# First key weights landed and split in four pieces; value-weight split and two masks moved behind the first scores

## The chip, the cores and the metric

One Trainium2 chip, eight cores. Each core runs the same program on one of eight batch entries, and the cores exchange nothing; they share the chip's memory. The metric is the device time of the slowest core in microseconds (us). Each core has a matrix engine (PE), a vector engine (DVE), a scalar engine (ACT), a general engine (POOL) and a queue engine (SP) that issues most transfers. Each engine runs its own list of instructions in order, and the lists are tied to one another by semaphores.

## The reference

Four cross-attention blocks stand in a row, all with the same context `ctx` (375 rows of 512 numbers for a core) and a running `x` (112 rows of 512). Only the first one matters for this change:

```
h = concatenate([ctx, x])                 # 487 rows; 488 columns in the kernel, one of them padding
q = x @ q_w + q_b;   k, v = split of (h @ kv_w + kv_b)    # 16 heads of 32
attn = softmax(where(mask, q k^T / 32, -inf));  y = attn @ v
y = y @ out_w + out_b + x;  y = rmsnorm(y)
x = gelu(y @ mlp_w1 + b1) @ mlp_w2 + b2 + x
```

L0 and L3 have this form with an integer mask (`mask_i`), L1 has two attentions of 16 wide heads with a bias row and no mask, L2 has one attention with a boolean mask (`mask_b`). All is float32.

## The kernel before

**The precision scheme.** A product that must keep float32 accuracy is made of three matmuls of rounded operands (`mm3`, L544 to L546): high x high, high x low, low x high. So each weight unit (a 512x512 block, 1 MB) that is used so is *split*: ACT writes the rounded high part (`hi_of`, L725), then DVE the remainder (`lo_of`, L865). Both go into `wsp`; the landed unit lies in `raw`. The context is split in the same way. The query weights and the first MLP weights are used unsplit.

**The plan.** A single list, `PLAN`, made by `make_plan`, orders everything. Each engine walks the whole list and issues its own part of each item. So the order of two items in the list is their order on every engine that has a part in both. The items that matter here are:

- `("split", unit, piece)`: ACT's high part, DVE's low part of one piece. ACT waits until the piece has landed, DVE until ACT has finished it.
- `("keys", 0, c)`: for c = 0 to 3, twelve matmuls of 488 columns on PE (four blocks k of the contraction, three matmuls each), then ACT's high part (L726) and DVE's low part (L866) of the result. Below they are called K0 to K3.
- `("scores", 0, 0, part)`: the six matmuls of two heads (L602), then DVE's mask-and-minimum for each of the two (L934). Below S0 and S1.
- `("exps", ...)`: ACT's exponentials (L784). `("other queries", 0)`: three pairs of DVE instructions on the query chunks 1 to 3 (L919, L865). `("norm", ...)`: DVE's reciprocal and scaling of two heads (L942, L946).
- `("values", 0, t)`: for t = 0 to 3, twelve matmuls of 512 columns on PE, then one ACT copy. Below V0 to V3. Block k of a `values` item waits for piece k // 2 of the value weights.
- `("masks",)`: three DVE instructions, two of which make the two masks and one the rows for L1. `("resid", 0)`: one DVE addition (L963).
- `("turn", 0, 0, 0)`: the first transposes (L619), with which the attention proper goes on.

Keys and values share two accumulation banks in turn, so the values item after K3 but one, V1, may start only when DVE has read K3.

**Landing.** SP issues the transfers in the order in which the plan first names the units: the query weights, the context, the first key weights `("k", 0)`, then five small inputs, then the first value weights `("v", 0)` and the rest. A unit is two transfers of 512 KB, each with a semaphore of its own. There are twelve slots; from the twelfth unit on SP waits until a slot's old unit has been read.

Of the kernel before, what the change touches and what calls it, by code (L numbers as in the profile page):

```python
# [29 lines left out]
KC = D // P  # L30
# [4 lines left out]
WT = KC * GF  # L35
# [45 lines left out]
for _n, _k in VECTORS:  # L81
    COL[_n] = NV
    NV += _k


def make_plan():
# [13 lines left out]
    def put(*items):  # L100
        plan.extend(items)
# [4 lines left out]
    def split(unit, pieces=(0, 1)):  # L106
        put(*[("split", unit, i) for i in pieces])
# [89 lines left out]

    split(("ctx", 0))
    put(("x_split", 0))
    split(("k", 0))  # L200
    put(("prepare",), ("query", 0))
    put(("keys", 0, 0), ("masks",), ("keys", 0, 1))
    split(("v", 0))
    first = first_scores(0)
    put(*first[:2], ("keys", 0, 2), *first[2:], ("keys", 0, 3), ("resid", 0), ("values", 0, 0), ("values", 0, 1))
    split(("k", 1))
    put(("values", 0, 2), ("values", 0, 3))
    wide_attention(0, [(1, c) for c in range(GC)], [both(("o", 0)), both(("v", 1))], [("values", 1, 0)], [("values", 1, 1)])
# [21 lines left out]
    first = first_scores(10)  # L230
# [23 lines left out]

READS = ("keys", "values", "query", "out", "fc1", "fc2")

UNITS, SPLITS, LAST_READ = [], [], {}
for _item in PLAN:
    _u = _item[1] if _item[0] in ("split", "load") else unit_of(_item) if _item[0] in READS else None
    if _u is not None and _u not in UNITS:  # L260
        UNITS.append(_u)
    if _item[0] == "split" and _u not in SPLITS:
        SPLITS.append(_u)
    if _item[0] in READS:
        LAST_READ[_u] = _item
# [55 lines left out]
HOME, HIGH = place_units()  # L321
ARRIVAL, _count = {}, [0] * SLOTS
for _u in UNITS:
    _count[HOME[_u][0]] += 1
    ARRIVAL[_u] = _count[HOME[_u][0]]


# [31 lines left out]
def program(nc, ctx_d, xt_d, x_d, w_d, vec_d, rows_d, value_rows_d, mask_int_d, mask_bool_d, out_d):  # L359
    with ExitStack() as st:  # L360
# [3 lines left out]
        def sem(name):  # L364
            return st.enter_context(nc.semaphore(name))
# [38 lines left out]
        vec_in, xt_in, x_in, mask_i_in, mask_b_in, rows_in = (  # L404
            sem(n + "_in") for n in ("vectors", "x_t", "x", "mask_int", "mask_bool", "value_rows"))
        brow_in = [sem(f"bias_row_in{i}") for i in range(2)]
        vrow_in = [sem(f"value_bias_in{i}") for i in range(2)]
        out_done = sem("out_stored")
        const = sem("constants")
# [13 lines left out]

        def in_raw(unit, piece):

            return raw_in[HOME[unit][0]][piece], 16 * ARRIVAL[unit]

        def raw_of(unit):
# [5 lines left out]
        def slot_free(old):  # L434
            return read_done(LAST_READ[old]) if LAST_READ[old] else split_done(old)

        def split_done(unit, piece=1):

            return w_split, 2 * SPLITS.index(unit) + piece + 1

        def read_done(item):

# [39 lines left out]
        @block.sync  # L482
        def _(sp):
            for unit in UNITS:
                slot, old = HOME[unit]
                if old is not None:
                    sp.wait_ge(*slot_free(old))
                for piece, arrived in enumerate(raw_in[slot]):
                    if unit[0] == "ctx":
                        ks = slice(2 * piece, 2 * piece + 2)  # L490
                        rows = raw_of(unit)[:, 0:KC * LP].rearrange("p (k t) -> p k t", k=KC)
                        sp.dma_start(rows[:, ks, 0:LC], ctx_d[:, ks, :]).then_inc(arrived, 16)
                        continue
                    half = slice(piece * WT // 2, (piece + 1) * WT // 2)
                    sp.dma_start(raw_of(unit)[:, half], w_d[WEIGHTS.index(unit)][:, half]).then_inc(arrived, 16)
                if unit == ("k", 0):

                    sp.dma_start(mask_i[0:LQ, 0:LC].bitcast(I32), mask_int_d.broadcast_to([LQ, LC])).then_inc(mask_i_in, 16)
                    sp.dma_start(x[0:LQ, :], x_d).then_inc(x_in, 16)
                    sp.dma_start(prob[0:LQ, 7, :].bitcast(U8)[:, 0:LC], mask_bool_d.broadcast_to([LQ, LC])).then_inc(mask_b_in, 16)  # L500
                    sp.dma_start(value_rows[0:8, 0, :], value_rows_d[0]).then_inc(rows_in, 16)
                    sp.dma_start(value_rows[0:8, 1, :], value_rows_d[1]).then_inc(rows_in, 16)
            sp.wait_ge(added, len(ADDS))
            sp.dma_start(out_d, x[0:LQ, :]).then_inc(out_done, 16)
            sp.wait_ge(out_done, 16)
# [35 lines left out]
        def _(pe):  # L541
# [11 lines left out]
            def keys(item, g, c):  # L553
                L, w = OF[g], [split_of(("k", g), s).rearrange("p (k f) -> p k f", k=KC) for s in (HI, LO)]
                if L.kind == "latent":
                    pe.wait_ge(x_split, LAYERS.index(L) // 4 + 1)
                bank_free(kv_free, KV_USERS, item, 2)
                b = KV_B[KV_USERS.index(item) % 2]
                for k in range(KC):
                    pe.wait_ge(*split_done(("k", g), k // 2))  # L560
                    last = mm3(b[:, 0:L.cols], lambda s: w[s][:, k, c * P:(c + 1) * P], lambda s: ctx[:, s, k, 0:L.cols], k == 0, k == KC - 1)
                last.then_inc(k_mm, 1)

# [154 lines left out]
        def _(act):  # L718
# [8 lines left out]

            def split(item, unit, piece):
                act.wait_ge(*in_raw(unit, piece))
                half = slice(piece * WT // 2, (piece + 1) * WT // 2)  # L730
                if unit[0] == "ctx":
                    act.wait_ge(const, 5)
                    ks = slice(2 * piece, 2 * piece + 2)
                    hi_of(ctx[:, HI, ks, 0:LP], raw_of(unit)[:, 0:KC * LP].rearrange("p (k t) -> p k t", k=KC)[:, ks, :]).then_inc(w_hi, 1)
                    return
                if piece == 0 and HIGH[unit][1] is not None:
                    act.wait_ge(*slot_free(HIGH[unit][1]))
                hi_of(split_of(unit, HI)[:, half], raw_of(unit)[:, half]).then_inc(w_hi, 1)
# [93 lines left out]
            first = True  # L832
# [29 lines left out]
        def _(dve):  # L862
# [10 lines left out]
                    last = dve.tensor_scalar(vec[:, c:c + w], vec[:, c:c + w], -L.scale, None, ALU.mult)  # L873
                last.then_inc(prepared, 1)

            def prepare_masks(item):

                dve.wait_ge(mask_clear, 3)
                dve.wait_ge(mask_i_in, 16)
                dve.tensor_scalar(mask_i[0:LQ, 0:LC], mask_i[0:LQ, 0:LC].bitcast(I32), 0.0, MASKED, ALU.is_equal, ALU.mult).then_inc(masks, 1)  # L880
                dve.wait_ge(mask_b_in, 16)
                dve.tensor_scalar(mask_b[0:LQ, :], prob[0:LQ, 7, :].bitcast(U8)[:, 0:LC], 0.0, BIG, ALU.is_equal, ALU.mult).then_inc(masks, 1)

                dve.wait_ge(rows_in, 32)
                dve.tensor_tensor(vrow[:], value_rows[0:8, 0, :], value_rows[0:8, 1, :], ALU.subtract).then_inc(prepared, 1)
                dve.wait_ge(masks, 2)

            def split(item, unit, piece):
                n = 2 * SPLITS.index(unit) + piece + 1
                dve.wait_ge(w_hi, n)  # L890
                half = slice(piece * WT // 2, (piece + 1) * WT // 2)
                if unit[0] == "ctx":
                    ks = slice(2 * piece, 2 * piece + 2)
                    src = raw_of(unit)[:, 0:KC * LP].rearrange("p (k t) -> p k t", k=KC)[:, ks, :]
                    lo_of(ctx[:, LO, ks, 0:LP], src, ctx[:, HI, ks, 0:LP]).then_inc(w_split, 1)
                    return
                lo_of(split_of(unit, LO)[:, half], raw_of(unit)[:, half], split_of(unit, HI)[:, half]).then_inc(w_split, 1)
# [127 lines left out]
            for item in PLAN:  # L1025
                if item[0] == "split":
                    split(item, *item[1:])
                elif item[0] == "prepare":
                    prepare(item)
                elif item[0] == "masks":  # L1030
                    prepare_masks(item)
                elif item[0] == "x_split":
                    x_split_lo(item, *item[1:])
                elif item[0] == "keys":
                    keys(item, *item[1:])
                elif item[0] == "query":
                    queries(item, item[1], [0])
                elif item[0] == "other queries":
                    queries(item, item[1], [1, 2, 3])
                elif item[0] == "scores":  # L1040
                    scores(item, *item[1:])
                elif item[0] == "norm":
                    norm(item, *item[1:])
                elif item[0] == "attended":
                    attended(item, *item[1:])
                elif item[0] == "resid":
                    resid(item, *item[1:])
                elif item[0] == "add":
                    add(item, *item[1:])
                elif item[0] == "layernorm":  # L1050
                    layernorm(item, *item[1:])
                elif item[0] == "turn_h":
                    turn_h(item, *item[1:])
                elif item[0] == "fc1":
                    fc1(item, *item[1:])
# [79 lines left out]
```

## Time and profile before

| | us |
|---|---|
| device time, median of 3 runs | 551.43 (550.58 to 551.54) |
| the profiled execution, device time | 549.31 |
| its span on the slowest core (core 5) | 547.5 |
| spans of the eight cores | 543.8 to 547.5 |
| PE busy on core 5 | 502.3 (92% of the span) |
| DVE busy | 309.8 (57%) |
| ACT busy | 294.4 (54%) |

The span runs from the first to the last instruction of a core; the device time holds 1.8 us around it. PE's busy share is high all through except at the start, where the weights have to land, and at short waits. A busy PE may be a slow one: the clock that it is granted is at times half of the full one.

### The profile page before, as it was taken

What the parts mean: (1) busy time and instruction counts of PE and PEld (TensorE: products, weight loads), DVE (VectorE), ACT (ScalarE), POOL (GpSimd) and SP (SyncE); (2) the same over time, 40 slices, a digit from 0 to 9 for tenths busy, and PEclk for the clock granted to TensorE, in tenths of its full rate; (3) what the DMA queues carried; (4) which work ended last, traced back from release to release, by engine and by line L of the source; (5) the groups of instructions that cost most, each with busy time, mean ns of one, the idle gap of its engine ahead of it and who ended that gap; (6) DMA issues with size and microseconds to landing.
All of it is one profiled execution on the core that took longest, in us unless ns stands there. A gap on an engine that the chain in (4) does not pass through costs nothing.

```text
span 547.5 us, 8826 instructions; the slowest of 8 cores (543.8 to 547.5 us)
## 1 busy us (share of the span) xinstructions
PE 502.3 (92%) x3224; PEld 427.6 (78%) x3224; DVE 309.8 (57%) x681; ACT 294.4 (54%) x634; POOL 14.5 (3%) x33
## 2 busy tenths in 40 slices
PE   3799998989989999999999999898988998988697
PEld 3577777868879899888999999787756887755595
DVE  2656823765565657744656567376455374575263
ACT  2447734664565656735565556365365464466261
POOL 0000000010000000010000000000000100000000
PEclk9989898999999999999999999999769998978799
DMA  8997037991511909380544539589920189620000
GB/s 242 280 315 237 0 127 224 255 304 49 181 51 22 280 7 269 117 248 1 148 159 133 176 103 280 172 210 332 239 82 2 43 261 299 203 75 1 2 1 18
DMA packets 24281, 84.19 MB, mean 154 GB/s; under 512 B 3088, under 2 KB 3968, under 8 KB 24240
## 3 DMA queue, kind: packets, MB, share of 16 engines
q1 hardware_dynamic: 22976, 81.17, 48.6%
q0 software_dynamic: 976, 2.08, 1.9%
q8 instruction: 28, 0.46, 0.4%
q10 hardware_dynamic: 288, 0.37, 0.2%
q14 instruction: 13, 0.11, 0.1%
HBM read 83.37 MB, written 0.23 MB: 153 GB/s over the span
## 4 chain that ended last, share of the span: by engine, by line
PE 60%; issue 26%; DVE 5%; ACT 5%; DMA 2%; SPq 1%; POOL 0%; POOLq 0%
PE bank L544 12%; PE bank L546 12%; PE bank L545 11%; PE bank L675 9%; PE bank L586 5%; PE bank L602 4%; PE bank L619 3%; PE bank L632 3%; DVE wsp L865 2%; DMA raw<-weights 2%; ACT prob L784 1%; ACT wsp L725 1%; ACT L721 1%; PE bank L640 1%; DVE prob L934 1%
## 5 line engine op out<-in xcount | busy, mean ns | idle before, releaser
L865 DVE TENSOR_TENSOR wsp<-raw,wsp 128x1024 fp32r<-128x1024 f32 x98 | 117.3, 1223 | 36.1 <-ACT wsp L725 35.9
L725 ACT ACTIVATE wsp<-raw 128x1024 fp32r<-128x1024 f32 x98 | 100.2, 1056 | 15.1 <-PE bank L546 12.7
L544 PE MATMUL bank<-ctx,wsp 128*128 128x376 f32 (+1 forms) x176 | 65.2, 370 | 2.6 <-DVE wsp L865 2.6
L675 PEld LDWEIGHTS bank<-hT,raw 128*128 128x128 f32 x512 | 63.3, 204 | 4.6 <-issue 3.7
L675 PE MATMUL bank<-hT,raw 128*128 128x112 f32 x512 | 63.7, 288 | 3.1 <-ACT hT L726 3.1
L545 PE MATMUL bank<-ctx,wsp 128*128 128x376 f32 (+1 forms) x176 | 61.5, 349 | 0.0
L546 PE MATMUL bank<-ctx,wsp 128*128 128x376 f32 (+1 forms) x176 | 61.4, 349 | 0.0
L544 PE MATMUL bank<-wsp,ctx 128*128 128x512 f32 (+3 forms) x140 | 57.6, 412 | 0.2 <-DVE wsp L865 0.2
L586 PE MATMUL bank<-hT,raw 128*128 128x112 f32 x352 | 46.8, 297 | 10.9 <-DMA hT<-x_t 8.2
L546 PE MATMUL bank<-wsp,ctx 128*128 128x512 f32 (+3 forms) x140 | 55.7, 398 | 0.0
L545 PE MATMUL bank<-wsp,ctx 128*128 128x512 f32 (+3 forms) x140 | 55.6, 397 | 0.0
L586 PEld LDWEIGHTS bank<-hT,raw 128*128 128x128 f32 x352 | 45.3, 212 | 11.8 <-issue 11.1
L602 PE MATMUL bank<-K,Q 32*112 32x488 f32 (+2 forms) x240 | 49.6, 397 | 3.3 <-DVE low L934 2.5
L725 ACT ACTIVATE V<-bank 128x512 f32<-128x512 f32 (+3 forms) x35 | 21.0, 599 | 58.8 <-PE bank L546 58.8
L619 PE MATMUL bank<-ident,prob 112*128 112x112 f32 (+3 forms) x272 | 40.2, 281 | 8.7 <-DVE prob L946 8.5
L619 PEld LDWEIGHTS bank<-ident,prob 112*128 112x128 f32 (+3 forms) x272 | 32.2, 153 | 17.0 <-issue 13.4
L602 PEld LDWEIGHTS bank<-K,Q 32*112 32x112 f32 (+1 forms) x240 | 29.2, 183 | 13.9 <-issue 6.2
L544 PEld LDWEIGHTS bank<-ctx,wsp 128*128 128x128 f32 x176 | 33.7, 192 | 6.9 <-issue 5.1
L784 ACT ACTIVATE prob<-prob,low 112x488 f32<-112x488 f32 (+1 forms) x48 | 31.7, 664 | 8.8 <-DVE low L934 8.8
L827 ACT ACTIVATE prob<-bank,vec 128x112 f32<-128x112 f32 x64 | 17.5, 361 | 33.1 <-PE bank L675 33.1
L546 PEld LDWEIGHTS bank<-ctx,wsp 128*128 128x128 f32 x176 | 34.0, 193 | 1.2
L866 DVE SCALAR_TENSOR_TENSOR K<-bank,vec,K 128x375 fp32r<-128x375 f32 (+2 forms) x44 | 27.5, 625 | 13.2 <-ACT K L726 13.2
(88 smaller groups left out, 734.6 us busy)
## 6 DMA issues: line engine op xcount, KB each, us to landing
raw<-weights SPq DMA_DIRECT2D x152, 512.0 KB, 7.7
brow<-bias_rows POOLq DMA_DIRECT2D x9, 224.0 KB, 7.6
raw<-ctx_t SPq DMA_DIRECT2D x2, 375.0 KB, 9.1
hT<-x_t ACTq DMA_DIRECT2D x1, 224.0 KB, 7.3
x<-x_rows SPq DMA_DIRECT2D x1, 224.0 KB, 13.0
out<-x SPq DMA_DIRECT2D x1, 224.0 KB, 2.4
mask_i<-mask_int SPq DMA_DIRECT2D x1, 164.1 KB, 12.3
vec<-vectors ACTq DMA_DIRECT2D x1, 138.0 KB, 8.4
```

The costliest lines, as they stand in the source:

```text
L544: pe.matmul(out, lhs(HI), rhs(HI), start=start, stop=False)
L545: pe.matmul(out, lhs(HI), rhs(LO), start=False, stop=False)
L546: return pe.matmul(out, lhs(LO), rhs(HI), start=False, stop=stop)
L586: last = pe.matmul(half_bank((T_B, Q_B), c), w[:, k, c * P:(c + 1) * P], hT[:, k, :], start=k == H_ORDER[0], stop=k == H_ORDER[-1])
L602: last = pe.matmul(S_B[S_USERS.index(user) % 2][0:LQ, 0:L.cols], Q[r, a, c * LQ:(c + 1) * LQ], K[r, slot, b, 0:L.cols], start=(a, b) == (H ...
L619: last = pe.transpose(b[0:m, n * LQ:(n + 1) * LQ], prob[0:LQ, score_row(g, SCORE[g, c] + j), t0:t0 + m], ident[0:LQ, 0:LQ])
L675: last = pe.matmul(b[:, c * LQ:(c + 1) * LQ], w[:, k, c * P:(c + 1) * P], hT[:, k, :], start=k == H_ORDER[0], stop=k == H_ORDER[-1])
L725: return act.activation(dst, src, ACT.Copy, scale=scale)
L784: act.activation(row, src, ACT.Exp, bias=low[0:LQ, n % 8:n % 8 + 1], scale=-1.0, accum_out=den[0:LQ, n % 8:n % 8 + 1]).then_inc(s_exp, 1)
L827: last = act.activation(gelu[:, u % 2, c * LQ:(c + 1) * LQ], b[:, c * LQ:(c + 1) * LQ], function, bias=vec[:, at:at + 1])
L865: return dve.tensor_tensor(dst, src, hi.bitcast(F32), ALU.subtract)
L866: return dve.scalar_tensor_tensor(dst, src, bias, hi.bitcast(F32), ALU.add, ALU.subtract)
```

## The change

Four things change. The first key weights land in four transfers of 256 KB instead of two of 512 KB, each with its own semaphore, and ACT and DVE split them in four pieces; each of K0's four blocks k waits for its own piece. The split of the value weights, which stood ahead of S0, goes behind S1 (piece 0) and behind K3 (piece 1). The item with the two masks is divided: the integer mask stays, the boolean mask and the L1 rows go behind piece 1. `("resid", 0)` goes behind V1. The slots that the planner gives to the units are the same as before, and so is everything from the split of `("k", 1)` on.

```
+def pieces_of(unit):
+    return 4 if unit == ("k", 0) else 2
...
     split(("ctx", 0))
     put(("x_split", 0))
-    split(("k", 0))
+    split(("k", 0), range(pieces_of(("k", 0))))
     put(("prepare",), ("query", 0))
-    put(("keys", 0, 0), ("masks",), ("keys", 0, 1))
-    split(("v", 0))
+    put(("keys", 0, 0), ("mask",), ("keys", 0, 1))
     first = first_scores(0)
-    put(*first[:2], ("keys", 0, 2), *first[2:], ("keys", 0, 3), ("resid", 0), ("values", 0, 0), ("values", 0, 1))
+    put(*first[:2], ("keys", 0, 2), *first[2:4])
+    split(("v", 0), (0,))
+    put(*first[4:], ("keys", 0, 3))
+    split(("v", 0), (1,))
+    put(("other masks",), ("values", 0, 0), ("values", 0, 1), ("resid", 0))
     split(("k", 1))
...
+        first_k_in = [sem(f"first_keys_in{i}") for i in range(4)]
...
-                    half = slice(piece * WT // 2, (piece + 1) * WT // 2)
+                    half = part_of(unit, piece)
                     sp.dma_start(raw_of(unit)[:, half], w_d[WEIGHTS.index(unit)][:, half]).then_inc(arrived, 16)
...
-                    pe.wait_ge(*split_done(("k", g), k // 2))
+                    pe.wait_ge(*split_done(("k", g), k * pieces_of(("k", g)) // KC))
```

`first_scores(0)` is S0, its exponentials, S1, its exponentials, the other queries, and two norms, in this order; `first[:2]`, `first[2:4]` and `first[4:]` are these three groups.

On DVE, before, from the low part of K0 to the first other query. The two `wsp` rows of one shape are the value weights' pieces; `bank0` and `bank1` are the keys' banks, `bank2` and `bank3` those of the scores:

```order
L866 SCALAR_TENSOR_TENSOR K<-bank0,vec,K 128x488
L880 TENSOR_SCALAR mask_i<-mask_i 112x375
L882 TENSOR_SCALAR mask_b<-prob 112x375
L885 TENSOR_TENSOR vrow<-prob 8x512
L866 SCALAR_TENSOR_TENSOR K<-bank1,vec,K 128x488
L865 TENSOR_TENSOR wsp_49<-raw,wsp_49 128x1024 x2
L934 ISA prob,low<-bank2,mask_i 112x488
L934 ISA low 112x1
L934 ISA prob,low<-bank3,mask_i 112x488
L934 ISA low 112x1
L866 SCALAR_TENSOR_TENSOR K<-bank0,vec,K 128x488
```

On DVE, in the changed kernel, from the last other query to the residual: the second `wsp` row is the value weights' piece 1, and the one `K` row is the low part of K3.

```order
L881 TENSOR_TENSOR Q<-prob,Q 128x112
L962 RECIPROCAL rden<-den 112x2
L966 TENSOR_SCALAR prob<-prob,rden 112x488 x2
L962 RECIPROCAL rden<-den 112x2
L966 TENSOR_SCALAR prob<-prob,rden 112x488 x2
L882 SCALAR_TENSOR_TENSOR K<-bank1,vec,K 128x488
L881 TENSOR_TENSOR wsp_49<-raw,wsp_49 128x1024
L902 TENSOR_SCALAR mask_b<-prob 112x375
L905 TENSOR_TENSOR vrow<-prob 8x512
L983 TENSOR_TENSOR xb<-x,brow 112x512
```

The pair of `wsp` rows has left its place between K1 and the scores of S0. Piece 1 now stands behind both norms and K3; piece 0 (not in these rows) stands between S1's scores and the other queries.

On ACT, before, from K0 to the first value copy. The `prob,den` rows are the exponentials of S0 and of S1:

```order
L726 ACTIVATE K<-bank0,vec 128x488
L726 ACTIVATE K<-bank1,vec 128x488
L725 ACTIVATE wsp_49<-raw 128x1024 x2
L784 ACTIVATE prob,den<-prob,low 112x488 x2
L726 ACTIVATE K<-bank0,vec 128x488
L784 ACTIVATE prob,den<-prob,low 112x488 x2
L726 ACTIVATE K<-bank1,vec 128x488
L725 ACTIVATE V<-bank0 128x512
```

On ACT, in the changed kernel, the same stretch:

```order
L742 ACTIVATE K<-bank0,vec 128x488
L742 ACTIVATE K<-bank1,vec 128x488
L800 ACTIVATE prob,den<-prob,low 112x488 x2
L742 ACTIVATE K<-bank0,vec 128x488
L800 ACTIVATE prob,den<-prob,low 112x488 x2
L741 ACTIVATE wsp_49<-raw 128x1024
L742 ACTIVATE K<-bank1,vec 128x488
L741 ACTIVATE wsp_49<-raw 128x1024
L741 ACTIVATE V<-bank0 128x512
```

Piece 0 of the value weights has moved behind S1's exponentials, piece 1 behind K3.

## Rows read from the trace of the kernel before

**Rows 1.** The page, busy time: engine, us (share of the span), instructions.

```profile
PE 502.3 (92%) x3224; PEld 427.6 (78%) x3224; DVE 309.8 (57%) x681; ACT 294.4 (54%) x634; POOL 14.5 (3%) x33
```

**Rows 2.** Chain that ended last, 0 to 60 us: start, us, what.

```profile
4.08 12.32 DMA raw<-weights
```

**Rows 3.** Timeline of SP, core 5: start, us, instruction; the first key weights' issues.

```profile
3.11 1.73 SPq L495 DMA_DIRECT2D raw<-weights  x2
```

**Rows 4.** Timeline of ACT, core 5, 12 to 30 us.

```profile
16.43 1.06 ACT L725 ACTIVATE wsp<-raw 128x1024 fp32r<-128x1024 f32 x1 [0.94 <-DMA raw<-weights]
...
23.08 0.67 ACT L726 ACTIVATE K<-bank,vec 128x488 fp32r<-128x488 f32 x1 [1.91 <-PE bank L546]
...
27.71 0.70 ACT L784 ACTIVATE prob<-prob,low 112x488 f32<-112x488 f32 x1 [2.07 <-DVE low L934]
...
29.09 0.65 ACT L726 ACTIVATE K<-bank,vec 128x488 fp32r<-128x488 f32 x1
```

**Rows 5.** Timeline of DVE, core 5, 12 to 36 us.

```profile
17.52 1.22 DVE L865 TENSOR_TENSOR wsp<-raw,wsp 128x1024 fp32r<-128x1024 f32 x1 [0.77 <-ACT wsp L725]
...
23.85 0.73 DVE L866 SCALAR_TENSOR_TENSOR K<-bank,vec,K 128x488 fp32r<-128x488 f32 x1 [0.81 <-ACT K L726]
24.73 2.36 DVE L865 TENSOR_TENSOR wsp<-raw,wsp 128x1024 fp32r<-128x1024 f32 x2 [0.15 <-ACT wsp L725]
27.01 0.66 DVE L934 CUSTOM_DVE_ANT_0 prob<-bank,mask_i 112x488 f32<-112x488 f32 x1
...
29.77 0.73 DVE L866 SCALAR_TENSOR_TENSOR K<-bank,vec,K 128x488 fp32r<-128x488 f32 x1 [1.51 <-ACT K L726]
30.41 0.66 DVE L934 CUSTOM_DVE_ANT_0 prob<-bank,mask_i 112x488 f32<-112x488 f32 x1
...
31.58 0.21 DVE L919 CAST Q<-prob 128x112 fp32r<-128x112 f32 x1
...
32.90 0.16 DVE L942 RECIPROCAL rden<-den 112x2 f32<-112x2 f32 x1
...
34.83 0.72 DVE L866 SCALAR_TENSOR_TENSOR K<-bank,vec,K 128x488 fp32r<-128x488 f32 x1
```

**Rows 6.** Timeline of PE, core 5, 18 to 30 us.

```profile
18.80 0.49 PE L544 MATMUL bank<-ctx,wsp 128*128 128x488 f32 x1 [0.34 <-DVE wsp L865]
...
20.24 0.38 PE L544 MATMUL bank<-ctx,wsp 128*128 128x488 f32 x1
...
22.97 0.93 PE L602 MATMUL bank<-K,Q 32*112 32x488 f32 x6
23.82 0.49 PE L544 MATMUL bank<-ctx,wsp 128*128 128x488 f32 x1
...
27.82 1.41 PE L602 MATMUL bank<-K,Q 32*112 32x488 f32 x6 [1.06 <-DVE low L934]
29.16 0.49 PE L544 MATMUL bank<-ctx,wsp 128*128 128x488 f32 x1
```

**Rows 7.** Timeline of ACT, core 0: the last piece of the first key weights.

```profile
17.42 1.06 ACT L725 ACTIVATE wsp<-raw 128x1024 fp32r<-128x1024 f32 x1 [1.16 <-DMA raw<-weights]
```

**Rows 8.** Timeline of PE, core 0: the first matmul of V1, and the first transposes.

```profile
36.61 0.50 PE L544 MATMUL bank<-wsp,ctx 128*128 128x512 f32 x1 [0.76 <-DVE K L866]
...
45.07 0.93 PE L619 MATMUL bank<-ident,prob 112*128 112x112 f32 x8
```

**Rows 9.** Timeline of PE, core 5: the first transposes.

```profile
44.61 0.93 PE L619 MATMUL bank<-ident,prob 112*128 112x112 f32 x8
```

**Rows 10.** Core 5, stretch of K3: length, busy us, granted clock, DMA share, GB/s.

```profile
29.16:33.40 4.24, 4.24 (x13) 3.52 (x13) 3.49 (x13) 2.06 (x6) 0.00 (x0) 0.60 0.99 326
```

**Rows 11.** Waits of SP over the span: engine line, releaser: us, times, longest.

```profile
SPq L495 <- PE bank L546: 165.9, 31, 36.3
```

**Rows 12.** Spans and mean granted clock of two cores.

```profile
core 0: 544.6 us, clock 0.966
core 5: 547.5 us, clock 0.956
```

More of the change, by code:

```diff
@@ L255 @@
 READS = ("keys", "values", "query", "out", "fc1", "fc2")
-UNITS, SPLITS, LAST_READ = [], [], {}
+UNITS, SPLITS, SPLIT_AT, LAST_READ = [], [], {}, {}
 for _item in PLAN:
@@ L262 @@
     if _item[0] == "split" and _u not in SPLITS:
+        SPLIT_AT[_u] = sum(pieces_of(u) for u in SPLITS)
         SPLITS.append(_u)
@@ L323 @@
 for _u in UNITS:
-    _count[HOME[_u][0]] += 1
+    _count[HOME[_u][0]] += _u != ("k", 0)
     ARRIVAL[_u] = _count[HOME[_u][0]]
@@ L424, in in_raw @@
         def in_raw(unit, piece):
+            if unit == ("k", 0):
+                return first_k_in[piece], 16
             return raw_in[HOME[unit][0]][piece], 16 * ARRIVAL[unit]
@@ L435, in slot_free, with split_done, part_of @@
             return read_done(LAST_READ[old]) if LAST_READ[old] else split_done(old)
-        def split_done(unit, piece=1):
-            return w_split, 2 * SPLITS.index(unit) + piece + 1
+        def split_done(unit, piece=None):
+            return w_split, SPLIT_AT[unit] + (pieces_of(unit) if piece is None else piece + 1)
+        def part_of(unit, piece):
+            width = WT // pieces_of(unit)
+            return slice(piece * width, (piece + 1) * width)
         def read_done(item):
@@ L487, in _ @@
                     sp.wait_ge(*slot_free(old))
-                for piece, arrived in enumerate(raw_in[slot]):
+                for piece, arrived in enumerate(first_k_in if unit == ("k", 0) else raw_in[slot]):
                     if unit[0] == "ctx":
@@ L729, in split @@
                 act.wait_ge(*in_raw(unit, piece))
-                half = slice(piece * WT // 2, (piece + 1) * WT // 2)
+                half = part_of(unit, piece)
                 if unit[0] == "ctx":
@@ L874, in prepare, with prepare_mask @@
                 last.then_inc(prepared, 1)
-            def prepare_masks(item):
+            def prepare_mask(item):
                 dve.wait_ge(mask_clear, 3)
@@ L880, in prepare_masks, with prepare_other_masks @@
                 dve.tensor_scalar(mask_i[0:LQ, 0:LC], mask_i[0:LQ, 0:LC].bitcast(I32), 0.0, MASKED, ALU.is_equal, ALU.mult).then_inc(masks, 1)
+                dve.wait_ge(masks, 1)
+            def prepare_other_masks(item):
                 dve.wait_ge(mask_b_in, 16)
@@ L886, in prepare_masks @@
                 dve.wait_ge(masks, 2)
+                dve.wait_ge(prepared, 2)
             def split(item, unit, piece):
-                n = 2 * SPLITS.index(unit) + piece + 1
-                dve.wait_ge(w_hi, n)
-                half = slice(piece * WT // 2, (piece + 1) * WT // 2)
+                dve.wait_ge(w_hi, SPLIT_AT[unit] + piece + 1)
+                half = part_of(unit, piece)
                 if unit[0] == "ctx":
@@ L1029, in _ @@
                     prepare(item)
-                elif item[0] == "masks":
-                    prepare_masks(item)
+                elif item[0] == "mask":
+                    prepare_mask(item)
+                elif item[0] == "other masks":
+                    prepare_other_masks(item)
                 elif item[0] == "x_split":
```

## The prediction

> **What bounds the kernel now.** I read the page first: PE is busy for 502.3 of 547.5 us [rows 1], so whatever moves PE's list early on tends to move the end. Then the chain of work that ended last, for the first 60 us: it begins with a landing of weights that is under way for 12.32 us [rows 2] and goes on through ACT and DVE to PE. So the start is bound by the landing of the first key weights, and this is the only long stretch of the chain in a transfer. Last the timelines of the engines from 12 to 45 us. Up to the first transposes PE has almost no idle time but three waits: 0.34 us for the second piece of the key weights before K0's last six matmuls, 1.06 us ahead of S1, and the change of stage behind it [rows 6]. The wait ahead of S1 is for a bank of scores, which DVE frees late because it splits the value weights first (24.73 to 27.01) and reads S0 after [rows 5].
>
> All is judged at one point: the start of the first transposes. It is 44.61 on core 5 [rows 9] and 45.07 on core 0 [rows 8]. Behind it the lists of all engines are those of before, and SP's long waits are for PE (165.9 us in 31 waits for the matmuls of L546 alone [rows 11]), so the later transfers move with PE. I carry a shift at this point to the end undiminished.
>
> **The change part by part.** All times are core 5's, the slowest core, if no other is named.
>
> *Four pieces.* The last byte of the key weights lands where it did, so ACT starts on the last piece at 16.43 as before [rows 4]. A quarter takes ACT between half of 1.06 and the 0.67 of a 488-column row [rows 4]: 0.60. It takes DVE between half of 1.22 and 0.73 [rows 5]: 0.67. DVE starts 1.09 after ACT's start of a 1.06 us piece, so 0.03 behind its end. The last split then runs from 17.06 to 17.73 instead of 17.52 to 18.74, and PE's last block starts 0.06 later, at 17.79 instead of 18.80: 1.01 us. Behind it stand three matmuls instead of six. Twelve matmuls and the start of S0 take 22.97 - 20.24 = 2.73, 0.22 for one [rows 6], so three fewer are worth 0.66. K1 starts at 18.57 instead of 20.24: a gain of 1.67. Two more issues on SP cost 1.73 us of SP's time, that of the two issues there are now [rows 3]; the small inputs and the value weights are issued that much later. As the transfers land up to 12 us after issue [rows 2], they wait in the engines' queues and not for SP, and I cost this at nothing. If that cover is gone it costs up to 1.73 us.
>
> The page "DMA: Bandwidth & Descriptors" of the Trainium skill, section "Bandwidth", tells to batch a transfer to 1 MiB or more, and its section "Anatomy of one DMA" puts 2.0 us of fixed cost on each. By that rule two more transfers in a row, each paid in full, would land the last piece about 4 us later instead of at the same time. The trace speaks for the same time, as 12.32 us of flight behind an issue of 0.9 us is time in a queue.
>
> *Up to S1.* S0 starts at 21.30, K2 at 22.15 [rows 6]. ACT reads K1 at 23.08 - 1.67 = 21.41 and DVE 0.77 later, at 22.18 [rows 4, 5]. Now DVE has no weights ahead of it. It starts on S0's scores 0.64 behind the K row (29.77 to 30.41), at 22.82 instead of 27.01 [rows 5]. The 1.06 us wait ahead of S1 is gone: S1 follows K2 at 22.15 + 2.83 = 24.98, and K3 starts at 25.83 instead of 29.16. Here PE is 3.3 us ahead. The two masks that move are hidden on both sides (K1's low part waited 0.81 for ACT behind them [rows 5]): nothing.
>
> *The value weights.* From here the order on ACT and DVE decides. ACT starts the exponentials of S0 at 22.82 + 0.70 = 23.52, K2 when PE is done, 23.08 - 20.24 = 2.84 plus 0.1 behind its start, at 25.09; DVE takes K2 at 25.83 and S1's scores at 26.47. ACT starts S1's exponentials at 27.17 and is through 1.38 later [rows 4], at 28.55. Only then comes piece 0 of the value weights. DVE, which has had nothing since 27.64, starts on it at 29.64. V0 may begin 1.28 later (17.52 to 18.80 [rows 5, 6]), at 30.92. K3 ended at 28.66, so PE waits 2.3 us.
>
> DVE then goes on without a gap: 1.14 for the piece (half of 24.73 to 27.01), 1.32 for the other queries (31.58 to 32.90), 1.93 for the norms (32.90 to 34.83), 0.64 for K3's low part. Piece 1 starts at 29.64 + 1.14 + 1.32 + 1.93 + 0.64 = 34.67 and V0's third block at 35.95. V0's first six matmuls are over at 32.4. So **PE waits another 3.5 us**, and this is the wait that ends last.
>
> Behind it stand 42 matmuls of V0 to V3. On core 0, 36 of them take 45.07 - 36.61 = 8.46 [rows 8], 0.235 each; 42 take 9.87. The transposes start at 45.82. **On core 5 that is 1.2 us later than 44.61.** It is so although core 5 had lost time at K3: the granted clock was 0.60 over its 4.24 us [rows 10], a loss of 0.40 x 4.24 = 1.7. On core 0, which kept the full clock there, V1 waited 0.76 for DVE to read K3 [rows 8], and the transposes stood at 17.42 + 27.65 [rows 7, 8]. The changed order gives 16.43 + 29.39, so core 0 loses 1.7. DVE's list was already almost the bound; the change puts a piece of weights that PE needs at once behind 3.25 us of work that PE needs much later. `resid` and the two masks come behind piece 1 and take nobody's time: DVE is next needed for the split of `("k", 1)`, behind V1.
>
> *The clock.* PE idles 2.3 and then 3.5 us, with 1.5 us of work between. Before, core 5 idled 1.06 us ahead of S1 and soon stood at the low one of the two levels, 1.2 GHz, for most of K3 [rows 6, 10]. With longer idle times close together I expect a low stretch on nearly every core, mostly over V0 and V1, where it counts. I price it by core 5's own, 1.7, and take 1.5, since its first part may fall into the wait.
>
> The page "TensorE: Matmul & The Clock Gate" of the Trainium skill, section "What's actually happening", says that the throttled state is the default and activity releases it. By that the low stretch moves here from K3 to the values; by the trace alone, where core 0 had much the same waits and none, it is only likely. With it the shift is 2.7, without it 1.2.
>
> **Sum.** +1.2 + 1.5 = +2.7 us for the slowest core: 549.31 becomes 552.0 for the profiled execution. That execution lies 2.1 under the median of the runs, 551.43, so the median becomes **554.1**.
>
> **The rivals.** A measurement of this kernel can tell about 0.2%, 1.1 us, from no change.
>
> - *No low stretch behind the wait*: +1.2 on core 5, 552.6. For it speaks core 0, which kept its clock through a wait. Against it, the idle time is several times as long. Chance 0.17, most of it slower by a hair.
> - *The shift is taken up later*, or the last quarter lands about a microsecond sooner than the half did: 551.4. Against it, SP's waits are for PE, and no byte is saved. Chance 0.10.
> - *Faster, by the clock of the slowest core.* The time is that of the core that the throttle treats worst. Core 5 had a mean clock of 0.956 and 547.5 us, core 0 0.966 and 544.6 [rows 12]. If the new timing gave the worst core the clock of core 0, and the values met no low stretch, it is +1.2 - 2.9 = -1.7: 549.7. It decides if the low stretches of the rest of the kernel cost the slowest core over 1.2 us less. Nothing in the change acts on them. Chance 0.08.
> - *Two costs more*: a second low stretch (2.7 + 1.5 = 4.2), or a landing later by SP's 1.73 us (4.4): 555.7. The queue speaks against the second, and the first needs both waits to be paid. Chance 0.15.
> - The forecast: 0.50.
>
> **How the numbers follow.** The range leaves out the faster rival and the ends of the last: 551.3 to 556.0. Slower takes the forecast, the last rival, and 0.12 of the first: 0.77. Within 0.2% are 0.05 of the first and the second: 0.15. Faster: 0.08.
>
> **What would show it.** In the changed profile K1 should start 1.7 us sooner, against the landing of the last piece, than it did, S0's scores on DVE some 4 us sooner, and PE should have no wait ahead of S1. V0 should show two waits for the `wsp` split, of about 2.3 and 3.5 us. The transposes should stand 29.4 us behind ACT's start on the last key piece, or about 31 with a low stretch. The prediction is wrong if V0's second wait is under 1.5 us, if the last quarter lands more than a microsecond earlier or later than the half did, or if the shift at the transposes is not found at the end.

## The result, and the profile after

The changed kernel takes 553.11 us against 551.26 (medians of 20 runs each): slower by 1.85 us, ratio 1.0034, 95% interval 1.0023 to 1.0045. In a second comparison on another chip it was 1.0031 (1.0016 to 1.0045). The forecast was 554.1 in a range of 551.3 to 556.0. The profiled execution took 552.55 us; its slowest core, core 7, has a span of 550.7 us. In some executions of either kernel the cores of a die ran at a much lower clock and took up to a tenth longer; all ratios leave these out, and so does every mean over executions below.

ACT's timeline on core 7: start, us, instruction. The last key piece, the exponentials of S0, and piece 0 of the value weights:

```profile
16.71 0.63 ACT L741 ACTIVATE wsp<-raw 128x512 fp32r<-128x512 f32 x1 [0.43 <-DMA raw<-weights]
...
23.88 0.70 ACT L800 ACTIVATE prob<-prob,low 112x488 f32<-112x488 f32 x1 [1.44 <-DVE low L954]
...
28.92 1.04 ACT L741 ACTIVATE wsp<-raw 128x1024 fp32r<-128x1024 f32 x1
```

DVE's timeline on the same core: last key piece, S0's first scores, then the value weights' two pieces with K3's row ahead of the second:

```profile
17.38 0.69 DVE L881 TENSOR_TENSOR wsp<-raw,wsp 128x512 fp32r<-128x512 f32 x1 [0.37 <-ACT wsp L741]
...
23.18 0.65 DVE L954 CUSTOM_DVE_ANT_0 prob<-bank,mask_i 112x488 f32<-112x488 f32 x1
...
29.99 1.22 DVE L881 TENSOR_TENSOR wsp<-raw,wsp 128x1024 fp32r<-128x1024 f32 x1 [1.91 <-ACT wsp L741]
31.13 0.21 DVE L939 CAST Q<-prob 128x112 fp32r<-128x112 f32 x1
...
32.45 0.16 DVE L962 RECIPROCAL rden<-den 112x2 f32<-112x2 f32 x1
...
34.38 0.72 DVE L882 SCALAR_TENSOR_TENSOR K<-bank,vec,K 128x488 fp32r<-128x488 f32 x1
35.02 1.22 DVE L881 TENSOR_TENSOR wsp<-raw,wsp 128x1024 fp32r<-128x1024 f32 x1
```

PE's timeline on the same core: K1's first matmul, S1, K3, V0's first and third block, the first transposes:

```profile
18.90 0.39 PE L560 MATMUL bank<-ctx,wsp 128*128 128x488 f32 x1
...
25.38 0.91 PE L618 MATMUL bank<-K,Q 32*112 32x488 f32 x6
26.23 0.49 PE L560 MATMUL bank<-ctx,wsp 128*128 128x488 f32 x1
...
31.36 0.47 PE L560 MATMUL bank<-wsp,ctx 128*128 128x512 f32 x1 [2.22 <-DVE wsp L881]
...
36.29 0.69 PE L560 MATMUL bank<-wsp,ctx 128*128 128x512 f32 x1 [3.30 <-DVE wsp L881]
...
47.71 0.93 PE L635 MATMUL bank<-ident,prob 112*128 112x112 f32 x8
```

The landing differs from core to core and from execution to execution (ACT starts on the last key piece at 15.59 to 19.08 before and at 16.48 to 18.73 after), so every place is counted from that start, called A. K1 stands at A + 2.19 where it stood at A + 3.81 [rows 4, 6]. S1 stands at A + 8.67 with no wait, where it waited 1.06 and stood at A + 11.39 [rows 6]. Then V0 shows the two waits, 2.22 and 3.30 us, both for `wsp` on DVE. DVE's own list between its two `wsp` rows has no gap: other queries, norms, K3. The transposes stand at A + 31.00, before at A + 28.18 on core 5 [rows 4, 9] and A + 27.65 on core 0 [rows 7, 8].

The granted clock in the stretch from 28 to 46 us, on core 7 and on core 1 (columns as in [rows 10]):

```profile
core 7: us, PE busy (x) PEld busy (x) DVE busy (x) ACT busy (x) POOL busy (x), PEclk, DMA share, GB/s
28.00:46.00 18.00, 12.48 (x47) 9.32 (x46) 9.79 (x22) 7.15 (x12) 0.00 (x0) 0.91 1.01 330
...
core 1: us, PE busy (x) PEld busy (x) DVE busy (x) ACT busy (x) POOL busy (x), PEclk, DMA share, GB/s
28.00:46.00 18.00, 13.22 (x42) 9.72 (x41) 8.63 (x21) 6.58 (x11) 0.00 (x0) 0.72 0.98 311
```

A mean of 0.91 is one stretch at the low level, 1.2 GHz; core 1's 0.72 is three times that loss. All eight cores have one at least, against four of eight before. Core 0's fell into the waits: its transposes stand at A + 29.40. Five cores stand at 30.96 to 31.00, cores 1 and 5 at 32.0 to 32.1. The mean of the eight is A + 31.06, before A + 28.29: **2.8 us later at the transposes, 1.85 at the end** (of the slowest core; the two profiled executions alone differ by 3.24, from 549.31 to 552.55, and the mean spans of their eight cores by 1.5, from 545.3 to 546.8).

The mean before holds something else. On its cores 3 and 4, PE ran a part of K0 at the low clock, and K1 stood at A + 4.78 and A + 5.64. This was so on 8 of the 40 cores of the five profiles with the key weights in two pieces, and on none of the 48 cores of the six with four pieces, where K1 stands at A + 2.35 at the latest.

### The profile page after: what moved, and what is told of

Read it like the earlier page. It is cut to its first block, busy times and chain, and to the rows that moved or that the text cites. A ratio compares the mean times of both kernels' runs of the same rounds, so it can differ in the third digit from the quotient of the medians.

```text
span 550.7 us, 8833 instructions; the slowest of 8 cores (544.6 to 550.7 us)
## 1 busy us (share of the span) xinstructions
PE 503.5 (91%) x3224; PEld 428.6 (78%) x3224; DVE 310.0 (56%) x683; ACT 294.6 (53%) x636; POOL 14.5 (3%) x33
## 4 chain that ended last, share of the span: by engine, by line
PE 57%; issue 26%; DVE 5%; ACT 5%; POOL 0%; POOLq 0%
PE bank L560 11%; PE bank L562 11%; PE bank L561 11%; PE bank L691 9%; PE bank L602 5%; PE bank L618 4%; PE bank L635 3%; PE bank L648 2%; DVE wsp L881 2%; ACT prob L800 1%; ACT L737 1%; ACT wsp L741 1%; PE bank L656 1%; DVE prob L966 1%; DVE prob L954 1%
## 5 line engine op out<-in xcount | busy, mean ns | idle before, releaser
L881 DVE TENSOR_TENSOR wsp<-raw,wsp 128x1024 fp32r<-128x1024 f32 (+1 forms) x100 | 117.7, 1201 | 38.1 <-ACT wsp L741 37.9
L741 ACT ACTIVATE wsp<-raw 128x1024 fp32r<-128x1024 f32 (+1 forms) x100 | 100.7, 1038 | 14.5 <-PE bank L562 12.6
L691 PEld LDWEIGHTS bank<-hT,raw 128*128 128x128 f32 x512 | 63.2, 204 | 4.6 <-issue 3.7
L691 PE MATMUL bank<-hT,raw 128*128 128x112 f32 x512 | 63.6, 287 | 3.0 <-ACT hT L742 3.0
L560 PE MATMUL bank<-ctx,wsp 128*128 128x376 f32 (+1 forms) x176 | 64.5, 367 | 0.0
L560 PE MATMUL bank<-wsp,ctx 128*128 128x512 f32 (+3 forms) x140 | 58.5, 418 | 5.7 <-DVE wsp L881 5.7
L561 PE MATMUL bank<-ctx,wsp 128*128 128x376 f32 (+1 forms) x176 | 60.8, 346 | 0.0
L562 PE MATMUL bank<-ctx,wsp 128*128 128x376 f32 (+1 forms) x176 | 60.8, 346 | 0.0
L602 PE MATMUL bank<-hT,raw 128*128 128x112 f32 x352 | 48.1, 302 | 11.2 <-DMA hT<-x_t 8.5
L561 PE MATMUL bank<-wsp,ctx 128*128 128x512 f32 (+3 forms) x140 | 56.3, 402 | 0.0
L562 PE MATMUL bank<-wsp,ctx 128*128 128x512 f32 (+3 forms) x140 | 56.2, 401 | 0.0
L602 PEld LDWEIGHTS bank<-hT,raw 128*128 128x128 f32 x352 | 46.6, 217 | 12.2 <-issue 11.4
L560 PEld LDWEIGHTS bank<-wsp,ctx 128*128 128x128 f32 (+3 forms) x140 | 26.6, 190 | 13.1 <-DVE wsp L881 4.4
L560 PEld LDWEIGHTS bank<-ctx,wsp 128*128 128x128 f32 x176 | 33.4, 190 | 3.9 <-issue 2.7
```

The source lines that it names most:

```text
L560: pe.matmul(out, lhs(HI), rhs(HI), start=start, stop=False)
L561: pe.matmul(out, lhs(HI), rhs(LO), start=False, stop=False)
L562: return pe.matmul(out, lhs(LO), rhs(HI), start=False, stop=stop)
L602: last = pe.matmul(half_bank((T_B, Q_B), c), w[:, k, c * P:(c + 1) * P], hT[:, k, :], start=k == H_ORDER[0], stop=k == H_ORDER[-1])
L691: last = pe.matmul(b[:, c * LQ:(c + 1) * LQ], w[:, k, c * P:(c + 1) * P], hT[:, k, :], start=k == H_ORDER[0], stop=k == H_ORDER[-1])
L741: return act.activation(dst, src, ACT.Copy, scale=scale)
```

## The experiments

Ratios are to the kernel before, run on the same chip, with 95% intervals; where a place is given for all cores it is from the timelines of the eight cores.

**The four pieces alone.** The changed kernel with the order of before:

```
-    put(("keys", 0, 0), ("mask",), ("keys", 0, 1))
+    put(("keys", 0, 0), ("mask",), ("other masks",), ("keys", 0, 1))
+    split(("v", 0))
     first = first_scores(0)
...
+    put(*first[:2], ("keys", 0, 2), *first[2:], ("keys", 0, 3), ("resid", 0), ("values", 0, 0), ("values", 0, 1))
```

> The four pieces of the first key weights alone; value weights' split, masks and residual where they were before. Theory of the pieces (last split 1.0 us shorter, three matmuls fewer behind it): first transposes about 26.6 us behind ACT's start on the last key piece with no low clock stretch (27.65 before on core 0), more exactly 1.67 less than before, so 549.6 us against 551.3, ratio 0.997. Rival (the start is bound elsewhere, or smaller transfers land later): ratio 1.000 or more, and the last piece taken up over 1 us later than before.

Measured: ratio 0.9964 (0.9945 to 0.9982), 548.54 us. On core 6, with A at 17.04:

```profile
17.04 0.63 ACT L738 ACTIVATE wsp<-raw 128x512 fp32r<-128x512 f32 x1 [0.55 <-DMA raw<-weights]
```

```profile
26.86 1.40 PE L615 MATMUL bank<-K,Q 32*112 32x488 f32 x6 [1.06 <-DVE low L951]
43.65 0.93 PE L632 MATMUL bank<-ident,prob 112*128 112x112 f32 x8
```

The wait of 1.06 ahead of S1 is back, and the transposes stand at A + 26.6; the best cores show 26.06, which is 1.6 under the best of before (27.65). The ratio, 2.0 us in an interval from 1.0 to 3.0, holds the 1.67 that was forecast. The key weights land no later: the mean A over eight cores is 16.66 here. The value weights came late on two cores, 3 and 7. On core 7, with A at 15.94, ACT and then PE stood so:

```profile
22.73 1.06 ACT L738 ACTIVATE wsp<-raw 128x1024 fp32r<-128x1024 f32 x1 [1.07 <-DMA raw<-weights]
```

```profile
27.83 1.41 PE L615 MATMUL bank<-K,Q 32*112 32x488 f32 x6 [3.16 <-DVE low L951]
```

No core of the five profiles with two pieces has such a wait of ACT for the value weights. In the changed kernel ACT takes them up over 6 us later, and none has it either; nor has the kernel with early pieces below, which takes the first one up as soon.

**The order alone.** `pieces_of` returns 2 for every unit.

> The new order with the key weights in two pieces as before. Theory of the order (piece 1 of the value weights stands behind other queries, norms and K3 on DVE): third block of V0 about 21.2 us behind ACT's start on the last key piece, transposes at about 31.1 behind it with no low stretch and 32.5 with one; time about 1.7 us over the changed kernel, so 554.8 us, ratio 1.0065. Rival (the order costs nothing and the loss comes from the pieces): ratio 1.000.

Measured: ratio 1.0071 (1.0048 to 1.0093), 554.35 us. On core 6:

```profile
16.42 1.06 ACT L741 ACTIVATE wsp<-raw 128x1024 fp32r<-128x1024 f32 x1 [1.06 <-DMA raw<-weights]
```

```profile
32.65 0.47 PE L560 MATMUL bank<-wsp,ctx 128*128 128x512 f32 x1 [2.22 <-DVE wsp L881]
37.57 0.67 PE L560 MATMUL bank<-wsp,ctx 128*128 128x512 f32 x1 [3.29 <-DVE wsp L881]
48.97 0.93 PE L635 MATMUL bank<-ident,prob 112*128 112x112 f32 x8
```

The third block stands at A + 21.15, as expected. The transposes stand at A + 31.03 to 33.78, 32.9 in the mean, where 32.5 was expected with one low stretch; four cores have a granted clock of 0.72 from 28 to 46 us. The two halves of the change add up: 0.9964 x 1.0071 = 1.0035, and the whole measured 1.0034; each half is known to 0.002.

**Piece 1 right behind piece 0.**

```
-    split(("v", 0), (0,))
+    split(("v", 0))
     put(*first[4:], ("keys", 0, 3))
-    split(("v", 0), (1,))
```

> The changed kernel with piece 1 of the value weights' split right behind piece 0, ahead of other queries, norms and K3. Theory of the order: V0's second wait goes; V1 then waits for DVE to read K3, which is at about 19.5 behind ACT's start on the last key piece, transposes at about 28.1; 1.3 us less than the changed kernel without its low stretch, 2.8 with: 550.3 to 551.8 us, ratio 0.998 to 1.001. Rival (the wait for piece 1 is not what costs): V0's second wait is seen gone but the time stays at 1.003.

Measured: ratio 0.9979 (0.9963 to 0.9995), 549.57 us. On core 4, with A at 16.88:

```profile
31.61 0.47 PE L559 MATMUL bank<-wsp,ctx 128*128 128x512 f32 x1 [2.21 <-DVE wsp L880]
36.53 0.50 PE L559 MATMUL bank<-wsp,ctx 128*128 128x512 f32 x1 [1.92 <-DVE K L881]
```

V0's second wait is gone, and V1 waits 1.92 us for K3's row on DVE, at A + 19.65. All eight cores have a granted clock of 0.91 from 28 to 46 us, but it costs little on six. On core 6, with A at 17.17, the low stretch begins in V0 (0.74 for the first matmul against 0.47), and the wait for K3 behind it shrinks by as much:

```profile
31.81 0.74 PE L559 MATMUL bank<-wsp,ctx 128*128 128x512 f32 x1 [2.22 <-DVE wsp L880]
36.74 0.50 PE L559 MATMUL bank<-wsp,ctx 128*128 128x512 f32 x1 [0.35 <-DVE K L881]
45.20 0.93 PE L634 MATMUL bank<-ident,prob 112*128 112x112 f32 x8
```

Six cores have their transposes at A + 28.02 to 28.12, where 28.1 was expected; on cores 0 and 4 the stretch falls behind the wait, and they stand at A + 29.6 and 29.7. Moving piece 1, one row of ACT and one of DVE, ahead of some 3 us of DVE's work takes 3 us off the changed kernel and makes it faster than before. So the place of piece 1 is the loss.

**Pieces early, K3 ahead.**

```
     first = first_scores(0)
-    put(*first[:2], ("keys", 0, 2), *first[2:4])
     split(("v", 0), (0,))
-    put(*first[4:], ("keys", 0, 3))
+    put(*first[:2], ("keys", 0, 2))
     split(("v", 0), (1,))
+    put(first[2], ("keys", 0, 3), *first[3:])
```

> The four key pieces, and piece 0 of the value weights ahead of S0's scores, piece 1 ahead of S1's scores, K3 ahead of S1's exponentials. By the durations of the kernel before no wait is left on PE from K1 to V3 but for the change of stage: transposes about 23.7 us behind ACT's start on the last key piece, against 28.3 before and 31.1 in the changed kernel; time 4.5 us under before, 546.8 us, ratio 0.992. Rival (the value weights land too late for so early a split): ACT waits for them at about 22 us, and the ratio is 0.995 or more.

Measured: ratio 0.9912 (0.9896 to 0.9928), 546.1 us, the best of all. On core 7, with A at 17.66, ACT takes up piece 0 with no wait for its landing, and behind K0 PE waits for no other engine up to the transposes, A + 23.89:

```profile
23.28 1.05 ACT L741 ACTIVATE wsp<-raw 128x1024 fp32r<-128x1024 f32 x1
28.14 1.05 ACT L741 ACTIVATE wsp<-raw 128x1024 fp32r<-128x1024 f32 x1
```

```profile
41.55 0.93 PE L635 MATMUL bank<-ident,prob 112*128 112x112 f32 x8
```

**The same order with the key weights in two pieces**: the last kernel with `pieces_of` returning 2 for every unit.

> The order with the early pieces (piece 0 ahead of S0, piece 1 ahead of S1, K3 ahead of S1's exponentials) with the key weights in two pieces. Theory: the two gains are independent, 1.7 us of the four pieces and about 3 us of the order: 1.7 us over the kernel with both, 547.8 us, ratio 0.994. Rival (one of the two hides the other): ratio as with both, 0.991, or that of the kernel before, 1.000.

Measured: ratio 0.9955 (0.9938 to 0.9971), 548.4 us; transposes at A + 25.5 on six cores. That is 1.6 more than with four pieces at the transposes, so there the gain of the pieces does not depend on the order; by the ratios it is 2.4 us at the end. The time expected, 547.8, was 0.6 too low.

**PE kept busy through V0's two waits.** Matmuls whose results nobody reads go into an idle bank:

```
                 for k in range(KC):
+                    if item == ("values", 0, 0) and k in (0, 2):
+                        for _ in range(9 if k == 0 else 14):
+                            pe.matmul(PV_B[:, :], ctx[:, HI, 0, 0:P], w[HI][:, 0, :] if k else K0W[:, 0, :], start=True, stop=True)
                     pe.wait_ge(*split_done(unit, k // 2))
```

> The changed kernel with 9 matmuls of 512 columns into an unused bank ahead of V0's first block and 14 ahead of its third, which fill PE's two waits without outlasting them; their results are read by nobody. Theory of the clock (the low stretch over V0 and V1 comes from PE's idle time in the waits): third block of V0 about 19.6 us behind ACT's start on the last key piece as in the changed kernel, transposes 29.4 behind it on every core instead of 31.1 on average, so up to 1.5 us less: 551.6 us, ratio about 1.001. Rival (the low stretches do not come from these waits, or are given back later): transposes at 31 on most cores, or ratio 1.003.

Measured: ratio 0.9997 (0.9984 to 1.0011), 550.96 us, with the third block where it was. On core 5, A at 17.01, and the clock on core 0 as one of eight with 1.00:

```profile
36.55 0.50 PE L560 MATMUL bank<-wsp,ctx 128*128 128x512 f32 x1 [0.18 <-DVE wsp L886]
46.41 0.93 PE L640 MATMUL bank<-ident,prob 112*128 112x112 f32 x8
```

```profile
28.00:46.00 18.00, 17.75 (x76) 13.74 (x75) 10.63 (x24) 7.62 (x12) 0.00 (x0) 1.00 1.01 319
```

Useless work makes the kernel 2 us faster (1.0034 to 0.9997): all transposes stand at A + 29.40 to 29.52. The granted clock is 1.00 in the stretch on all eight cores. So the low stretches come from PE's idle time in the two waits.

**The same in the kernel before**, with 4 such matmuls ahead of S1, so that the clocks of both orders can be taken out of the comparison.

```
+                if item == ("scores", 0, 0, 1):
+                    F = split_of(("k", 0), HI).rearrange("p (k f) -> p k f", k=KC)
+                    for _ in range(4):
+                        pe.matmul(PV_B[:, :], ctx[:, HI, 0, 0:P], F[:, 0, :], start=True, stop=True)
                 for a, b in ((HI, HI), (HI, LO), (LO, HI)):
```

> The kernel before with 4 matmuls of 512 columns into an unused bank ahead of S1, which fill most of PE's 1.06 us wait there; their results are read by nobody. Theory of the clock: the low stretch over K3, seen on four of eight cores, comes from that wait, so the transposes stand 27.7 us behind ACT's start on the last key piece on every core whose start is undisturbed, and the slowest core gains 0 to 0.5 us: ratio 0.999 to 1.000. Rival (what the low stretch costs shows in full in the slowest core): ratio 0.997.

Measured: ratio 0.9977 (0.9958 to 0.9997), 549.91 us; the transposes stand at A + 27.65 to 27.68 on seven cores, and the clock is 1.00 from 28 to 46 us on all eight. On core 6, with A at 17.14:

```profile
44.80 0.93 PE L623 MATMUL bank<-ident,prob 112*128 112x112 f32 x8
```

```profile
28.00:46.00 18.00, 17.05 (x80) 12.64 (x80) 9.54 (x25) 8.75 (x18) 0.00 (x0) 1.00 1.01 321
```

The low stretch over K3 came from the wait ahead of S1. Filling it was worth 1.3 us at the end, where I had expected 0.5 at most, and the rival's ratio, 0.997, is nearer. But the interval reaches from 0.2 to 2.3 us and holds the rival's 0.997 as well as 0.999: that such a stretch costs the slowest core more than the 0.5 us it costs at the transposes is not shown.

**The masks and the residual alone**, moved in the kernel before:

```
-    put(("keys", 0, 0), ("masks",), ("keys", 0, 1))
+    put(("keys", 0, 0), ("mask",), ("keys", 0, 1))
...
-    put(*first[:2], ("keys", 0, 2), *first[2:], ("keys", 0, 3), ("resid", 0), ("values", 0, 0), ("values", 0, 1))
+    put(*first[:2], ("keys", 0, 2), *first[2:], ("keys", 0, 3), ("other masks",), ("values", 0, 0), ("values", 0, 1), ("resid", 0))
```

> The kernel before with the second mask, the L1 rows and the residual moved behind K3, and nothing else. Theory: these three DVE instructions had 0.8 us of cover behind K0 and have cover behind K3 too; ratio 1.000. Rival (they are part of DVE's list that bounds the stretch): time falls or rises by 0.5 us or more and the transposes move by as much against the landing.

Measured: ratio 1.0009 (0.9997 to 1.0021). The best cores' transposes stand at A + 27.65 to 27.68, as before. These rows cost nothing that can be told here.

**The changed kernel again**, beside the filled kernel before:

> The changed kernel unaltered, on the chip of the filler in the kernel before. Theory: ratio 1.0035 as before; on its cores the third block of V0 about 19.57 us behind ACT's start on the last key piece and the transposes at 29.4 (no low stretch), 31.0 or 32.1. Rival (the first comparison was lucky on one side): ratio at 1.002 or below, or at 1.005 or above.

Measured: ratio 1.0031 (1.0016 to 1.0045).

## Why the prediction came out as it did

*Four pieces, 1.67 us: right.* K1 came 1.6 sooner against the landing. A quarter took ACT 0.63 and DVE 0.69, where 0.60 and 0.67 were used. The pieces alone gave 0.9964, some 2.0 us. The forecast did not count that K0's low stretches went, which the profile before has on two cores.

The last piece landed no later: the mean A is 17.05 over the 40 cores of five profiles with two pieces and 16.89 over the 40 cores of five with four pieces, with single cores from 15.5 to 19.3. The page "DMA: Bandwidth & Descriptors" of the Trainium skill tells to batch transfers to 1 MiB or more (section "Bandwidth") and gives the 2.0 us of fixed cost (section "Anatomy of one DMA") for transfers that the general engine issues; those here are issued by SP. Two such costs in a row, the 4 us that the prediction worked out as the other side, did not show.

The price of nothing for SP's longer issuing held in the changed kernel. It did not quite hold in the run with the pieces alone, where ACT waited up to 1.07 us for each value piece on two cores of eight; the forecast had named up to 1.73. With one profile, that the pieces are the cause is likely and not shown.

*Up to S1: right.* DVE took S0's scores at A + 6.47 (forecast A + 6.39), before at A + 10.58. The wait of 1.06 went.

*The value weights: right.* The waits were forecast as 2.3 and 3.5 us and were 2.22 and 3.30; V0's third block was forecast at A + 19.52 and stood at A + 19.58. Putting piece 1 ahead of the norms turned the loss into a gain, and both fillers together compare the orders at full clock: A + 27.66 and A + 29.4, the 1.7 that was forecast for core 0.

*The clock: the mechanism is right.* A low stretch on nearly every core was forecast, and it was there on all. With the waits filled, all eight cores of either order kept a granted clock of 1.00 from 28 to 46 us; unfilled, eight and four had a low stretch. By "TensorE: Matmul & The Clock Gate" of the Trainium skill, section "What's actually happening", activity is what releases the throttle; the two fillers agree. Its size at the transposes, 31.06 - 29.4 = 1.7, is near the 1.5 used.

*The sum: 2.7 forecast, 1.85 measured.* At the transposes the shift was 2.8. The step that missed is the one ahead of the sum, that a shift at this point is carried "to the end undiminished". From the transposes to the last instruction the eight cores took 500.1 us on average before and 498.5 after.

The lists of instructions there are the same, and what differs is the clock. The clock lost behind the transposes, that is, one minus the granted clock, summed over short stretches up to the last instruction, lies between 13.6 and 23.9 us on the 88 cores of all eleven profiles. The time behind the transposes rises with it by 0.83 us for each us lost, and scatters about that line by 0.5 us (an estimate from the windows of the profiles; correlation 0.98). The mean loss is 19.2 us before and 18.2 after, which is 0.9 us of the 1.6 by this line; the rest is scatter or open.

A single pair of profiles can't say whether such a gain belongs to the change, as cores of one kernel differ by up to 10 us of lost clock. Core 2 shows how a part can mislead (granted clock third from the right). In the kernel before:

```profile
46.00:100.00 54.00, 50.95 (x390) 40.59 (x387) 29.06 (x72) 32.15 (x72) 1.19 (x2) 0.91 0.45 138
100.00:540.00 440.00, 412.94 (x2684) 355.36 (x2683) 258.99 (x562) 243.10 (x531) 11.32 (x20) 0.97 0.51 145
```

And in the changed kernel:

```profile
46.00:100.00 54.00, 50.76 (x415) 40.13 (x414) 30.59 (x74) 34.02 (x77) 1.20 (x2) 1.00 0.44 137
100.00:540.00 440.00, 414.06 (x2662) 357.50 (x2662) 256.73 (x560) 242.57 (x528) 11.36 (x20) 0.95 0.49 144
```

It gained clock up to 100 us and lost it behind, and took 499.6 us from the transposes to the end before and 500.1 after. The mean of the eight cores is 0.955 before and 0.985 after from 46 to 100 us, and 0.964 and 0.961 behind it.

All executions together say more. The mean span of the eight cores is 545.8 us over 57 executions of the kernel before and 547.1 over 24 of the changed one, on several chips: 1.3 us, with a standard error of 0.25. The mean granted clock of the whole span is 0.9605 and 0.9613. So the changed kernel loses no more clock in all, though in the profiles it loses 1.7 us more of it over the values (0.86 on average from 28 to 46 us, against 0.955), and the end shows about what the change costs at full clock, 1.7 by the transposes. That speaks for the clock's part as the one that was not carried whole. Against it, filling the waits, which took away just this part, made the changed kernel 2.0 us faster at the end.

So which part of the shift is lost, and how, stays open. A tie between a low stretch over the values and fewer of them in the next 54 us does not hold throughout: with one the mean there is 0.974 (the changed kernel again), 0.978 (order alone) and 0.989 (pieces together), with the order of before 0.951 (pieces alone) and 0.955 (masks alone), but with no low stretch at all from 28 to 46 us it is 0.970 with either filler, and 0.951 and 0.963 with the pieces early. Nor is the size closed: the fillers give the change 1.1 us at full clock by their ratios (0.9997 - 0.9977), against 1.7 at the transposes, with intervals wide enough to hold both.

## What to carry to other kernels

Where engines walk one list, ask of each moved item what it now stands behind on every engine; here a weight split that PE needs at once was put behind 3.2 us of DVE work whose result PE needed some 10 us later, and the wait ate a gain of 1.7 us made at the landing. Place work by when the bounding engine needs it, and test the halves of a mixed change apart: they were worth 0.9964 and 1.0071. Sum a shift at a point of the profile, but keep what it owes to the clock apart, and judge that part over many executions: here cores of one kernel differ by up to 8 us behind that point by their clock alone, and a third of the 2.8 us was not found at the end.

## What the runs showed of the hardware

- Idle time of PE was paid twice here. Waits of 2.2 and 3.3 us brought low stretches worth 1.7 us more at the transposes, and matmuls that nobody reads, in those waits, made the kernel 2.0 us faster (1.0034 to 0.9997). In the kernel before, filling most of a wait of 1.06 us gave 1.3 us (0.2 to 2.3).
- A low stretch costs only what no later wait takes up: where it fell ahead of V1's wait for K3, the wait shrank from 1.92 to 0.35 us and the transposes stood 1.6 us sooner than where it fell behind.
- The time of the same 500 us of work differed by up to 8 us from core to core (495.0 to 503.2), and the granted clock accounts for all but about 0.5 us of it.
- A 1 MB unit in four transfers landed as soon as in two, with the DMA engines busy for 96% or more of the time from 4 to 16 us (before, changed, and pieces alone); the last quarter took ACT 0.63 us and DVE 0.69 us, just over half of 1.06 and 1.22.
